# Next scores ahead of P times V in attention, with the layer-norm sizes, statistics and weight-maker loads placed anew

## The chip, the cores and the metric

The kernel runs on one core of one Trainium2 chip. Its engines run side by side, each through its own list of instructions in order, and wait for one another on semaphores: TensorE (PE, matmuls), VectorE (DVE), ScalarE (ACT), GpSimd (POOL) and SyncE (SP, which here only issues DMAs). The metric is the time of one execution in microseconds (us); the median over three runs is given.

## The reference

One decoder block on 8 batches of 256 tokens with 512 features. It is, cut to its core:

```python
x = _layernorm(x + _L0_attn_ref(x, Wq, Wk, Wv, Wo, Wdown, Wup))        # 16 heads of 32, softmax
x = _layernorm(x + _L0_xattn_ref(x, ctx_2048, ctx_2048, decay))        # decayed running sum, no softmax
x = _layernorm(x + _L0_ffn_ref(x, gate_cp, up_cp, down_cp))            # silu(gate) * up, 512 -> 2048 -> 512

# attention: scores = q_r k_r^T * scale; y = softmax(scores) v_r; out = y Wo^T, with q, k, v taken down to rank 32
# xattn: kv = k * v; r_t = decay * r_(t-1) + kv_t along the 256 tokens; out = q * r     (q = x, k = v = ctx)
# ffn: the three weight matrices are splines: each entry is a cubic of the four control points around it
#      inter = silu(x gate_w^T) * (x up_w^T);  out = inter down_w^T
```

## The kernel before, in words

Nothing is left to a scheduler: the order of each engine's instructions is written by hand, in functions named after the engine (pe_batch, act_batch, dve_batch, pool_batch, then pe_step, act_step, dve_step). Most matmuls of float32 data run as three, on a high and a low part (lines 303 to 305), so PE is given much work and the others have parts to cut.

**The batches.** There is one stage for each batch b of 0 to 7, and in it four turns m of four heads each. A turn goes round the engines. PE makes the scores S (L478) and DVE takes the row maximum (dve_max, L821). ACT takes the exponentials with their row sums (act_exp, L665), PE transposes the probabilities (T, L490), and ACT copies one of the four heads' results out of the bank (L677) and DVE three (dve_heads, L835). DVE inverts the row sums (L827) and spreads each over the 32 columns of its head (L830); PE transposes that (R, L498), and ACT copies the result (L680). PE multiplies the probabilities by V (PV, L512), DVE scales the product (dve_y, L785), and ACT and POOL split it into high and low (L673, L921). Between these, PE runs projections for the next turn or batch, the output projection of the batch before, and "jobs" (L1096), which make the feed-forward weights. Also on DVE are, for the batch before: the statistics of the first layer norm (dve_stats with half 0, L795 to L801), the running sum (dve_scan, L896), the maximum that scales the second norm (dve_size, L806 to L810) and that norm's statistics (dve_stats with half 1). POOL answers to each with pool_norm1 (L951 to L957), pool_times (L965), pool_scaled (L972 to L977) and pool_norm2 (L983 to L1002). What pool_norm2 writes is the input of the feed-forward part, x2. SP stores it to memory (sp_store, L1070) and loads it again in the rows that the feed-forward blocks want.

**The feed-forward blocks.** Four blocks n of two batches each, in each eight steps g, one for each eighth of the hidden width: gate and up (pe_gate_up), silu on ACT (L1356), the product on DVE (dve_hm, L1398), its high part on ACT (L1369) and its low part on DVE (dve_hl, L1402), then the down product, which adds up over the steps in four banks. In block 0 the steps also run the last jobs, whose control points POOL loads in eight parts (pool_makers_out 0 to 7, L1150 and L1151), and batch 6's and batch 7's second norms are finished beside them. "Turns" within a step prepare the next block: x2 is loaded by SP (sp_x2in, x_in, L1228), transposed on PE (pe_xt, L1165), turned into features, and these are laid out anew by 16 SP DMAs for each half of a block (sp_features, L1220). In SP's queue stand, one behind the other: the first 16 features of block 0, the store of batch 6, the x_in loads 0 and 1 of block 1, 16 more features of block 0, and the x_in loads 2 and 3 of block 1. x_in loads alternate between two buffers.

A block ends in the step 0 of the next: dve_add (L1408) adds the four banks onto the residual, which POOL had loaded with one DMA of 1 MB (pool_res, L1490). DVE waits for that DMA:

```python
def dve_add(dve, n, t):
    if t == 0:
        dve.wait_ge(s["fres"], 16 * n + 16)
```

The residual of block 0 stands in POOL's list behind the second norm of batch 7. After block 3 come the last norm, on DVE and POOL (L1412 to L1640, L1426), and four output DMAs, issued by POOL (L1482).

## Time and profile before

| | |
|---|---|
| median of 3 runs | 684.94 us (684.87 to 685.0) |
| the profiled execution | 685.51 us, of which its span is 683.7 us |
| busy: PE, DVE, ACT, POOL | 656.8, 449.5, 347.7, 294.3 us (96%, 66%, 51%, 43% of the span) |
| TensorE's granted clock, mean over the span | 0.995 |
| PE on the chain that ended last | 78% |

The busy times are sums over instructions of one engine, so they tell what would be left to do if an engine never waited. The chain that ended last is followed back from the last instruction: the share of an engine there is the time that the end hung on it. The times in the rows below count from the span's start.

### The profile page before, as it was taken

The page shows a single profiled execution, that of the slowest core. Times are in us where ns is not written, and L with a number is a line of the kernel's source. Part 1 is how long each engine was busy: PE and PEld are TensorE (multiplying, and loading weights), DVE is VectorE, ACT ScalarE, POOL GpSimd, SP SyncE. Part 2 cuts the span into 40 slices and gives each one's busy share as a digit, 9 for nine tenths or more (in the row PEclk, how much of TensorE's full clock was granted, in tenths as well). Part 3 has the DMA queues.
Part 4 walks back from the last instruction along what each step waited for, and adds up shares of the span by engine and source line. Part 5 has one row for each costly group of instructions (what it writes and reads, how often), then busy time and mean ns, then how long its engine had stood idle before and what let it go on. Part 6 is the DMA issues. An engine that isn't in the chain of part 4 may idle for free.

```text
span 683.7 us, 12025 instructions
## 1 busy us (share of the span) xinstructions
PE 656.8 (96%) x4312; PEld 533.8 (78%) x4312; DVE 449.5 (66%) x826; ACT 347.7 (51%) x1002; POOL 294.3 (43%) x351
## 2 busy tenths in 40 slices
PE   9999999999999999999988799999999999999993
PEld 9597887878888788788865577888888888888883
DVE  3567687698686877878778688666544555354434
ACT  5566546637466565656667556552334233333230
POOL 1764486886638767594674836100100001000103
PEclk9999999999999999999999999999999999999997
DMA  9621020030220311121112672741193317340301
GB/s 329 221 80 62 1 87 7 2 125 1 94 62 2 133 52 32 63 72 41 40 65 47 159 173 72 210 105 40 35 239 78 81 32 198 72 101 0 124 1 61
DMA packets 22010, 58.06 MB, mean 85 GB/s; under 512 B 4032, under 2 KB 7232, under 8 KB 21056
## 3 DMA queue, kind: packets, MB, share of 16 engines
q1 hardware_dynamic: 16720, 44.45, 22.5%
q0 software_dynamic: 4944, 12.32, 5.9%
q8 instruction: 35, 0.57, 0.3%
q10 hardware_dynamic: 288, 0.52, 0.2%
q14 instruction: 23, 0.19, 0.1%
HBM read 32.11 MB, written 8.39 MB: 59 GB/s over the span
## 4 chain that ended last, share of the span: by engine, by line
PE 78%; DVE 12%; ACT 6%; issue 2%; POOL 1%; DVEq 0%; POOLq 0%; ACTq 0%
PE bank L303 19%; PE bank L305 18%; PE bank L304 18%; PE bank L490 6%; ACT probs L665 5%; PE bank L478 4%; DVE recurrence_T L896 4%; PE bank L512 4%; DVE minus_max L821 3%; PE bank L1191 2%; PE bank L1096 2%; DVE probsT L835 2%; PE bank L529 1%; PE bank L316 1%; PE bank L498 1%
## 5 line engine op out<-in xcount | busy, mean ns | idle before, releaser
L665 ACT ACTIVATE probs<-bank,minus_max 128x256 f32<-128x256 f32 x256 | 117.3, 486 | 23.8 <-DVE minus_max L821 23.8
L303 PE MATMUL bank<-down,hidden_hi_lo 128*128 128x512 f32 x256 | 100.7, 393 | 1.5 <-DVE hidden_hi_lo L1402 1.5
L305 PE MATMUL bank<-down,hidden_hi_lo 128*128 128x512 f32 x256 | 100.5, 392 | 0.0
L304 PE MATMUL bank<-down,hidden_hi_lo 128*128 128x512 f32 x256 | 100.0, 391 | 0.0
L821 DVE TENSOR_REDUCE minus_max<-bank 128x2 f32<-128x512 f32 x128 | 79.3, 681 | 16.3 <-PE bank L478 16.3
L1398 DVE TENSOR_TENSOR hidden<-bank,silu 128x512 f32<-128x512 f32 x64 | 44.1, 689 | 60.9 <-PE bank L305 58.9
L1356 ACT ACTIVATE silu<-bank 128x512 f32<-128x512 f32 x64 | 38.3, 598 | 82.2 <-PE bank L305 81.3
L1402 DVE TENSOR_TENSOR hidden_hi_lo<-hidden,hidden_hi_lo 128x512 fp32r<-128x512 f32 x64 | 45.5, 711 | 40.9 <-ACT hidden_hi_lo L1369 40.8
L490 PE MATMUL bank<-ident,probs 128*128 128x128 f32 x512 | 65.5, 275 | 6.2 <-ACT probs L665 5.9
L1476 POOL TENSOR_TENSOR ffn_var_eps<-ffn_mean_var,constants 128x4 f32<-128x4 f32 x3 | 0.6, 196 | 156.5 <-DVE ffn_mean_var L1418 156.5
L490 PEld LDWEIGHTS bank<-ident,probs 128*128 128x128 f32 x512 | 56.6, 141 | 14.2 <-ACT probs L665 12.0
L1369 ACT CAST hidden_hi_lo<-hidden 128x512 fp32r<-128x512 f32 x64 | 39.8, 622 | 52.3 <-DVE hidden L1398 52.3
L835 DVE COPY probsT<-bank 128x512 f32<-128x512 f32 x96 | 60.1, 680 | 4.8 <-PE bank L490 4.7
L303 PEld LDWEIGHTS bank<-down,hidden_hi_lo 128*128 128x128 f32 x256 | 48.1, 188 | 11.5 <-DVE hidden_hi_lo L1402 1.9
L305 PEld LDWEIGHTS bank<-down,hidden_hi_lo 128*128 128x128 f32 x256 | 48.0, 188 | 10.3
L665 ACT ACTIVATION_READ_ACCUMULATOR probs<-bank,minus_max 128x1 f32 x256 | 55.9, 219 | 0.0
L304 PEld LDWEIGHTS bank<-down,hidden_hi_lo 128*128 128x128 f32 x256 | 48.1, 188 | 9.7
L303 PE MATMUL bank<-xT_hi_lo,wq_hi 128*128 128x256 f32 x128 | 38.7, 303 | 1.1 <-DVE spline_coef_T_down L773 0.4
L303 PE MATMUL bank<-xT_hi_lo,wk_hi 128*128 128x256 f32 x128 | 38.9, 304 | 0.0
L512 PE MATMUL bank<-probsT,V 128*32 128x256 f32 x512 | 36.8, 385 | 0.4 <-ACT inverse_by_query L680 0.4
L478 PE MATMUL bank<-k_heads,q_heads 32*128 32x256 f32 x512 | 36.7, 400 | 0.0
L305 PE MATMUL bank<-xT_hi_lo,wq_lo 128*128 128x256 f32 x128 | 36.1, 282 | 0.0
(170 smaller groups left out, 1610.8 us busy)
## 6 DMA issues: line engine op xcount, KB each, us to landing
features_by_group<-features_by_cell SPq DMA_DIRECT2D x128, 128.0 KB, 2.4
ctx_squared_T<-in_ctxT SPq DMA_DIRECT2D x8, 512.0 KB, 3.3
xres<-in_x SPq DMA_DIRECT2D x8, 512.0 KB, 4.6
x_in<-x SPq DMA_DIRECT2D x16, 256.0 KB, 3.1
x_residual<-x POOLq DMA_DIRECT2D x4, 1024.0 KB, 8.1
out_x<-x_residual POOLq DMA_DIRECT2D x16, 256.0 KB, 2.8
xin_T<-in_xT SPq DMA_DIRECT2D x7, 512.0 KB, 3.9
x<-x_rows SPq DMA_DIRECT2D x7, 512.0 KB, 4.1
```

The lines of the kernel that those rows point to most:

```text
L303: nc.tensor.matmul(out, wh, xh, start=first, stop=False)
L304: nc.tensor.matmul(out, wh, xl, start=False, stop=False)
L305: return nc.tensor.matmul(out, wl, xh, start=False, stop=last)
L478: last = nc.tensor.matmul(S[g][:, t * T:(t + 1) * T], qk[0][at, m, t * P:(t + 1) * P], qk[1][at, m, :], start=True, stop=True)
L490: last = nc.tensor.transpose(S[g][:, kt * T + t * P:kt * T + (t + 1) * P], probs[:, g, t, kt * P:(kt + 1) * P], ident[:])
L512: last = nc.tensor.matmul(MI[g * DH:(g + 1) * DH, 0:T], V[:, kt, h * DH:(h + 1) * DH], probsT[:, g, kt, :], start=kt == 0, stop=kt == TT - 1)
L665: inc(nc.scalar.activation(probs[:, g, t, :], S[g][:, t * T:(t + 1) * T], ACT.Exp, bias=nmax[:, g, t:t + 1], accum_out=rsum[:, t, g:g + 1] ...
L821: inc(nc.vector.tensor_reduce(nmax[:, g, :], S[g][:].rearrange("p (t k) -> p t k", t=TT), AX.X, ALU.max, negate=True), "max")
L835: inc(nc.vector.tensor_copy(probsT[:, g, :, :], S[g][:].rearrange("p (k t) -> p k t", k=2)), "ptv")
L1369: inc(nc.scalar.copy(hid[:, g % 2, 0, j, :], hm[:]), "hh")
L1398: inc(nc.vector.tensor_tensor(hm[:], U[:], sg[:], ALU.mult), "hm")
L1402: inc(nc.vector.tensor_tensor(hid[:, g % 2, 1, j, :], hm[:], hid[:, g % 2, 0, j, :].bitcast(F32), ALU.subtract), "hl")
```

## The change

It has seven parts.

1. In each batch PE issues the scores of turn m+1 ahead of PV of turn m, for m of 0 to 2; DVE takes the maximum of m+1 ahead of scaling y of m, and ACT splits y of m (act_yh) inside the exponentials of m+1, ahead of the last head group.
2. The spreading of the inverse row sums over 32 columns moves from DVE (L830) to ACT (act_wide), in all 32 turns. PE's R waits for ACT then.
3. The running sum of batches 0 to 6 moves on DVE from the last turn (ahead of y of turn 2 and the maximum of turn 3) to turn 2, ahead of the inverse; that of batch 7 moves from inside its batch to after it, and PE's transposes of it (pe_rs) with it.
4. One job more (20 in place of 19) is done ahead of the steps, and step (0,0) keeps one where it had two or three; in it the second half of the hidden width (hm, hl) no longer stands behind a job.
5. On DVE the size of batch 6 moves from batch 7 to after it, and the second norm's statistics of batch 6 from ahead of the steps to the end of step (0,1). For batch 7, the first norm's statistics move from the end of step (0,0) to that of (0,2), the size from (0,2) to (0,5), and the second norm's statistics from (0,3) to (0,7).
6. POOL's list is ordered anew between these and the makers' loads. SP's order stays as it was, up to the end.
7. The last scaling of block 3 moves from DVE to ACT (out = x * rstd - mean * rstd, the second factor made on POOL), and its output DMAs from POOL to SP.

```diff
@@ pe_batch (the same for m = 1, 2)
+
+        pe_s(pe, b, 1)
         if b == 0:
             pe_fold_o(pe, 3)
         pe_pv(pe, b, 0)
-
-        pe_s(pe, b, 1)
@@ act_exp
         for g in range(HG):
+            if m and g == HG - 1:
+                act_yh(act, b, m - 1)
@@ ACT
+    def act_wide(act, b, m):
+        act.wait_ge(s["rinv"], 4 * b + m + 1)
+        wait(act, "r", 4 * b + m)
+        src = rinv[:].rearrange("p t (g o) -> p t g o", o=1).to_broadcast([P, TT, HG, DH])
+        inc(nc.scalar.copy(rwide[:].rearrange("p t (g o) -> p t g o", g=HG), src), "rwide")
+
     def act_heads(act, b, m):
+        act_wide(act, b, m)
@@ dve_inverse
-        wait(dve, "r", 4 * b + m)
+        wait(dve, "rwide", 4 * b + m)
         inc(nc.vector.reciprocal(rinv[:], rsum[:]), "rinv")
-        dve.wait_ge(s["rinv"], 4 * b + m + 1)
-        src = rinv[:].rearrange("p t (g o) -> p t g o", o=1).to_broadcast([P, TT, HG, DH])
-        inc(nc.vector.tensor_copy(rwide[:].rearrange("p t (g o) -> p t g o", g=HG), src), "rwide")
@@ dve_batch
+        dve_max(dve, b, 2)
         dve_y(dve, b, 1)
-        dve_max(dve, b, 2)
         dve_extra(dve, b, 1)
-        if not proj:
-            dve_scan(dve, b, range(2))
+        if proj:
+            dve_scan(dve, b)
         dve_inverse(dve, b, 2)
         dve_heads(dve, b, 2)
-        if proj:
-            dve_scan(dve, b, range(KT))
...
-    AHEAD_JOBS = 2 * NG + 3
+    AHEAD_JOBS = 2 * NG + 4
@@ dve_step
-            if g == 0:
+            if g == 1:
+                dve_stats(dve, B - 2, 1)
+            elif g == 2:
                 dve_stats(dve, B - 1, 0)
-            elif g == 2:
+            elif g == 5:
                 dve_size(dve, B - 1)
-            elif g == 3:
+            elif g == 7:
                 dve_stats(dve, B - 1, 1)
@@ DVE, ahead of the steps
-            dve_stats(dve, B - 2, 1)
...
             dve_job(dve, 2 * NG, X)
+            dve_scan(dve, B - 1)
             dve_r1(dve, B - 1, 0)
             dve_job(dve, 2 * NG + 1, X)
+            dve_size(dve, B - 2)
             dve_r1(dve, B - 1, 1)
             dve_job(dve, 2 * NG + 2, X)
+            dve_job(dve, 2 * NG + 3, X)
@@ POOL, after the batches
+            pool_scaled(pool, B - 2)
+            pool_makers_out(pool, 2)
             pool_norm2(pool, B - 2)
-            pool_makers_out(pool, 2)
+            pool_makers_out(pool, 3)
             pool_norm1(pool, B - 1)
+            pool_makers_out(pool, 4)
             pool_times(pool, B - 1)
-            pool_makers_out(pool, 3)
-            pool_makers_out(pool, 4)
+            pool_makers_out(pool, 5)
+            pool_makers_out(pool, 6)
             pool_scaled(pool, B - 1)
-            pool_makers_out(pool, 5)
+            pool_makers_out(pool, 7)
             pool_norm2(pool, B - 1)
-            pool_makers_out(pool, 6)
-            pool_makers_out(pool, 7)
             pool_res(pool, 0)
```

PE in batch 1, turns 0 and 1, before (T of turn 0, R, PV, then the scores of turn 1 and the first projection):

```order
L490 MATMUL bank<-ident,probs 128x128 x16
L529 MATMUL bank<-ident,recurrence_T 128x128 x4
L498 MATMUL bank<-ident,row_sum_inverse_wide 128x128 x2
L529 MATMUL bank<-ident,recurrence_T 128x128 x4
L402 MATMUL bank<-ident,spline_coef_rows 128x128 x4
L512 MATMUL bank<-probsT,V 32x256 x8
L478 MATMUL bank<-k_heads,q_heads 128x256 x8
L303 MATMUL bank<-xT_hi_lo,wq_hi 128x256
```

and in the change:

```order
L402 MATMUL bank<-ident,spline_coef_rows 128x128 x4
L478 MATMUL bank<-k_heads,q_heads 128x256 x8
L512 MATMUL bank<-probsT,V 32x256 x8
L303 MATMUL bank<-xT_hi_lo,wq_hi 128x256
L304 MATMUL bank<-xT_hi_lo,wq_hi 128x256
```

The eight score matmuls and the eight of PV have changed places; the rest of PE's turn stands as it was.

DVE at the end of step (0,1) in the change (L1139 is the last job's low part, L801 to L807 are the statistics of batch 6, which the line numbers of the change call so, and L1400 begins step (0,2)):

```order
L1117 COPY_PREDICATED weights_now0<-masks_out0,bank7 128x256
L1211 TENSOR_TENSOR features_by_cell<-bank6,features_by_cell 128x512
L1139 TENSOR_TENSOR down2<-weights_now0,down2 128x256
L801 BN_STATS bn_stats<-residual_even 128x6 x2
L805 MEMSET behind 128x1
L807 BN_AGGR mean_var<-bn_stats 128x2 x2
L1400 TENSOR_TENSOR hidden<-bank5,silu 128x512
```

Before, the same statistics stood ahead of all steps:

```order
L1211 TENSOR_TENSOR features_by_cell<-bank5,features_by_cell 128x512
L1211 TENSOR_TENSOR features_by_cell<-bank6,features_by_cell 128x512
L795 BN_STATS bn_stats<-residual_even 128x6 x2
L799 MEMSET behind 128x1
L801 BN_AGGR mean_var<-bn_stats 128x2 x2
L1211 TENSOR_TENSOR features_by_cell<-bank4,features_by_cell 128x512
```

They moved past all of DVE's work for steps (0,0) and (0,1).

POOL at the end of its work for batch 7, before (the end of the second norm of batch 7, makers 6 and 7, and the residual of block 0):

```order
L995 TENSOR_TENSOR rstd_kept<-rstd,keep 128x2
L1002 TENSOR_SCALAR recurrence_plus_one<-residual_odd,mean_var,rstd_kept 128x512 x2
L1150 DMA makers_out0<-in_makers 128x256
L1151 DMA masks_out0<-in_masks 128x256
L1150 DMA makers_out1<-in_makers 128x256
L1151 DMA masks_out1<-in_masks 128x256
L1490 DMA x2_residual<-x2 128x2048
```

and in the change (L977 is the end of pool_scaled of batch 7, L1150 and L1151 load makers 7, L983 to L1002 are the second norm, and L1492 is the residual):

```order
L977 TENSOR_TENSOR eps3<-eps2,constants 128x2
L1150 DMA makers_out1<-in_makers 128x256
L1151 DMA masks_out1<-in_masks 128x256
L983 TENSOR_TENSOR var_eps<-mean_var,eps3 128x2
L985 TENSOR_TENSOR rstd<-var_eps,constants 128x2
L986 TENSOR_SCALAR scaled_size<-size_one 128x2
L988 TENSOR_TENSOR q1<-mean_var,scaled_size 128x2
L990 TENSOR_TENSOR q2<-q1,scaled_size 128x2
L992 TENSOR_SCALAR keep<-q2 128x2
L995 TENSOR_TENSOR rstd_kept<-rstd,keep 128x2
L1002 TENSOR_SCALAR recurrence_plus_one<-residual_odd,mean_var,rstd_kept 128x512 x2
L1492 DMA x2_residual<-x2 128x2048
```

The loads of makers 7 stand behind pool_scaled of batch 7 now, and the residual's directly behind the second norm, which DVE's statistics at the end of step (0,7) release.

## Rows read from the trace of the kernel before

**Rows 1.** Windows: busy us (and instructions) of each engine, granted clock, DMA share, GB/s.

```profile
50.00:350.00 300.00, 295.46 (x2500) 241.51 (x2497) 230.02 (x433) 178.40 (x629) 207.57 (x227) 1.00 0.16 52
350.00:400.00 50.00, 41.17 (x227) 28.80 (x226) 40.25 (x78) 31.55 (x87) 29.50 (x34) 1.00 0.43 113
```

**Rows 2.** Timeline of DVE, batch 4, turn 3: start, us, what, waited for.

```profile
227.11 4.88 DVE L896 TENSOR_TENSOR_SCAN recurrence_T<-decay,ctx_squared_T 128x256 f32<-128x256 f32 x4
```

**Rows 3.** Timeline of PE: turn 3 of batch 0, the first with a scan.

```profile
58.23 1.82 PE L490 MATMUL bank<-ident,probs 128*128 128x128 f32 x12
...
61.49 0.38 PE L498 MATMUL bank<-ident,row_sum_inverse_wide 128*128 128x128 f32 x2
```

**Rows 4.** Timeline of PE: turn 3 of batch 6, the last of seven.

```profile
321.44 2.22 PE L490 MATMUL bank<-ident,probs 128*128 128x128 f32 x16
324.20 0.38 PE L498 MATMUL bank<-ident,row_sum_inverse_wide 128*128 128x128 f32 x2
```

**Rows 5.** Timeline of PE: a turn without a scan, batch 4, turn 1.

```profile
213.56 1.91 PE L490 MATMUL bank<-ident,probs 128*128 128x128 f32 x16
...
216.01 0.39 PE L498 MATMUL bank<-ident,row_sum_inverse_wide 128*128 128x128 f32 x2
```

**Rows 6.** Timeline of DVE: two of batch 7's scans.

```profile
351.90 1.27 DVE L896 TENSOR_TENSOR_SCAN recurrence_T<-decay,ctx_squared_T 128x256 f32<-128x256 f32 x2
```

**Rows 7.** Timeline of DVE, steps (0,0) and (0,1).

```profile
385.36 1.27 DVE L795 BATCH_NORM_STATS2 bn_stats<-residual_odd 128x6 f32<-128x512 f32 x2
...
393.33 1.50 DVE L1402 TENSOR_TENSOR hidden_hi_lo<-hidden,hidden_hi_lo 128x512 fp32r<-128x512 f32 x1 [0.32 <-ACT hidden_hi_lo L1369]
...
397.12 0.41 DVE L1139 TENSOR_TENSOR down<-weights_now,down 128x256 fp32r<-128x256 f32 x1
```

**Rows 8.** Timeline of POOL: the second norm of batch 6.

```profile
379.00 0.19 POOL L983 TENSOR_TENSOR var_eps<-mean_var,eps 128x2 f32<-128x2 f32 x1
...
382.02 4.18 POOL L1002 TENSOR_SCALAR x_rows<-residual_even,mean_var,rstd_kept 128x512 f32<-128x512 f32 x2
```

**Rows 9.** Timeline of SP's queue, 372.4 to 381.5 us: features of block 0.

```profile
372.44 8.79 SPq L1220 DMA_DIRECT2D features_by_group<-features_by_cell  x14
```

**Rows 10.** DMA issues of 404.9 to 409.5 us: KB each, median us to landing.

```profile
x_in<-x SPq DMA_DIRECT2D x2, 256.0 KB, 3.4
makers_out<-in_makers POOLq DMA_DIRECT2D x1, 128.0 KB, 3.2
```

**Rows 11.** Timeline of PE, step (0,3): transposes of x_in 2, block 1.

```profile
411.98 0.60 PE L1165 MATMUL bank<-ident,x_in 128*128 128x128 f32 x4
```

**Rows 12.** Timeline of DVE: the last job's low part in step (0,5).

```profile
438.49 0.42 DVE L1139 TENSOR_TENSOR down<-weights_now,down 128x256 fp32r<-128x256 f32 x1 [0.47 <-ACT down L1124]
```

**Rows 13.** Timeline of POOL: the scaling of batch 7.

```profile
408.73 3.34 POOL L972 TENSOR_SCALAR residual_odd<-residual_odd,scale 128x512 f32<-128x512 f32 x2 [3.02 <-DVE scale L810]
```

**Rows 14.** Timeline of PE: the first job with makers 7.

```profile
445.93 0.50 PE L1096 MATMUL bank<-spline_coef_T_down,makers_out 128*128 128x256 f32 x2
```

**Rows 15.** Timeline of DVE: end of step (0,7), start of step (1,0).

```profile
457.97 0.69 DVE L1211 TENSOR_TENSOR features_by_cell<-bank,features_by_cell 128x512 fp32r<-128x512 f32 x1
...
462.10 1.44 DVE L1408 TENSOR_TENSOR x_residual<-bank,x_residual 128x512 f32<-128x512 f32 x2
464.24 0.69 DVE L1398 TENSOR_TENSOR hidden<-bank,silu 128x512 f32<-128x512 f32 x1 [0.69 <-PE bank L305]
```

**Rows 16.** The residual's four DMAs (source view of L1490).

```profile
DMA to landing us min/median/max: 5.0/8.1/9.2
```

**Rows 17.** Timeline of PE, step (1,1): up product of its first half.

```profile
467.47 0.39 PE L303 MATMUL bank<-features_by_group,spline_coef_T_up 128*128 128x512 f32 x1
```

**Rows 18.** Windows at the end, columns as in rows 1.

```profile
676.00:677.00 1.00, 0.00 (x0) 0.00 (x0) 0.92 (x3) 0.00 (x0) 0.40 (x1) 0.84 0.00 0
```

**Rows 19.** Timeline of PE: its first work.

```profile
1.50 6.32 PE L316 MATMUL bank<-ident 128*128 128x128 f32 x28 [1.50 <-POOL ident L1603]
```

**Rows 20.** Timeline of all engines, the last output.

```profile
677.58 2.34 POOL L1482 DMA_DIRECT2D out_x<-x_residual  x4
```

More of the change, by code:

```diff
@@ L279, in program @@
              "fres xt fxh fxl f fh fl w wa ws wh wl wld "
-             "g u silu hm hh hl hused d add bn mv ve rstd yout out moments").split()
+             "g u silu hm hh hl hused d add bn mv ve rstd yout out moments nm last").split()
     s = {n: sem(f"s_{n}") for n in names}
@@ L819, in dve_max @@
         for g in range(HG):
+            if b == 0 and m == 1 and g == 2:
+                dve_weight_lo(dve, "o", MT - 1)
             dve.wait_ge(s["s"], 16 * b + 4 * m + g + 1)
@@ L849, in dve_batch @@
         if b == 0:
-            for m in range(MT):
+            for m in range(MT - 1):
                 dve_weight_lo(dve, "o", m)
+        dve_max(dve, b, 1)
         dve_y(dve, b, 0)
-        dve_max(dve, b, 1)
         dve_extra(dve, b, 0)
@@ L888, in dve_batch, with dve_scan @@
             dve_extra(dve, b, 3)
-    def dve_scan(dve, b, part):
-        if 0 in part:
-            dve.wait_ge(s["csq"], 2 * b + 2)
-            wait(dve, "rs", 2 * b)
-        for k in part:
+    def dve_scan(dve, b):
+        dve.wait_ge(s["csq"], 2 * b + 2)
+        wait(dve, "rs", 2 * b)
+        for k in range(KT):
             inc(nc.vector.tensor_tensor_scan(rsT[:, k, :], dec[:, k:k + 1].to_broadcast([P, T]),
@@ L1040, in pool_batch @@
             pool_spline(pool, b, 3)
-        if post:
+        if post and b < B - 1:
             pool_scaled(pool, b - 1)
@@ L1254, in pe_down @@
             if n == 0:
-                pe.wait_ge(s["wld"], 2 * JT * g + 1)
+                wait(pe, "wld", 2 * JT * g)
+                pe.wait_ge(s["wl"], AHEAD_JOBS)
         if g == 0 and n == 0:
@@ L1304, in job_of @@
     def job_of(n, g, k):
-        i = AHEAD_JOBS + (2 * JT * g - 2 + k if g else k)
-        return i if n == 0 and i < NJOB and (g or k < 2) else None
+        i = AHEAD_JOBS + (2 * JT * g - 3 + k if g else k)
+        return i if n == 0 and i < NJOB and (g or k < 1) else None
     def pe_fill(pe, n, g, k):
@@ L1434, in dve_step @@
         dve_turn(dve, n, g, 0)
-        dve_fill(dve, n, g, 0)
-        if ends:
-            dve_add(dve, n - 1, 1)
-        dve_fill_lo(dve, n, g, 0)
         if before(n, g):
+            dve_fill(dve, n, g, 0)
+            if ends:
+                dve_add(dve, n - 1, 1)
+            dve_fill_lo(dve, n, g, 0)
             dve_fill(dve, n, g, 1)
@@ L1549, in _ @@
                 act_batch(act, b)
-            act_fh(act, 0, 0, B_)
-            act_fh(act, 0, 1, C_)
-            act_rs1(act, B - 1)
-            act_fh(act, 0, 2, A_)
-            act_fh(act, 0, 3, B_)
+            for q, out in enumerate((B_, C_, A_, B_)):
+                act_fh(act, 0, q, out)
             act_job_hi(act, 2 * NG - 1)
@@ L1561, in _ @@
                     act_step(act, n, g)
+            for t in range(BT):
+                act.wait_ge(s["nm"], t + 1)
+                inc(nc.scalar.activation(res[:, t, :], res[:, t, :], ACT.Identity, bias=fnm[:, t:t + 1], scale=frstd[:, t:t + 1]), "yout")
         @block.vector
@@ L1640, in _ @@
                 inc(nc.gpsimd.tensor_tensor(frstd[:, t:t + 1], fve[:, t:t + 1], half[:, 2, 0:1], ALU.pow), "rstd")
-            for t in range(BT):
-                pool_out(pool, NB - 1, t)
-            pool.wait_ge(s["out"], 16 * BT * NB)
+                pool.wait_ge(s["rstd"], NB + t)
+                inc(nc.gpsimd.tensor_scalar(fnm[:, t:t + 1], fmv[:, t, 0:1], frstd[:, t:t + 1], -1.0, ALU.mult, ALU.mult), "nm")
+            pool.wait_ge(s["out"], 16 * BT * (NB - 1))
         @block.sync
@@ L1691, in _ @@
                         sp_features(sp, n, g, c)
+            for t in range(BT):
+                sp.wait_ge(s["yout"], BT * (NB - 1) + t + 1)
+                inc(sp.dma_start(out_v[:, BT * (NB - 1) + t, :], res[:, t, :]), "last", 16)
+            sp.wait_ge(s["last"], 16 * BT)
     late.close()
```

71 lines of the change are left out of this document (32 added, 39 removed).

## The prediction

> **What bounds the kernel now.** I read the windows first, since the mean over the span mixes two kinds of work. From 50 to 350 us, the batches, PE is busy for 295.46 of 300 us; from 350 to 400, where the batches turn into feed-forward steps, for 41.17 of 50 [rows 1]. So in the batches there are some 4.5 us in all that a better order could give back and at the turn about 9; in the feed-forward steps PE hardly pauses, so whatever makes it wait there is added to the end in full. Then I read PE's timeline for the places where the 4.5 us lie, and the timelines of DVE, POOL and SP's queue from 370 to 470 us for what each loads, and how long ahead of its reader.
>
> **Part 1 to 3, the batches.** The lost time lies in turn 3. There DVE runs the scans, 4.88 us for four [rows 2], and only behind them y of turn 2 and the maxima of turn 3, so ACT's exponentials and PE's transposes come late. From the start of the transposes to R takes 3.26 us in batch 0 [rows 3] and 2.76 in batch 6 [rows 4], where a turn without a scan takes 2.45 [rows 5]. Over the seven batches the excess comes to 6.1 us by those distances (.8, 1.5, 1.5, 0, 1.0, 1.0, .3), and with the starts that are late too I count 6.9. The change puts the scans in turn 2, behind the maxima, where they delay only the inverse row sums of that turn. In other turns PE works through, so that scores earlier by a microsecond give nothing there.
>
> What can be lost again: a scan takes .64 us where POOL stands (1.27 for two [rows 6]) and 1.22 in the batches [rows 2]. Four fast ones end before the exponentials do, four slow ones about 2 us after, and R's inverse, which now passes DVE and then ACT, waits for them. I take 1.2 us lost in all, which gives **-5.7**. The ends: -6.9 with nothing lost, +3 if all seven are slow and PE has no cover (some 1.4 us each). The spreading itself, moved to ACT, lies beside PE's projections in all 32 turns and costs nothing there; without them R would come later by its length in each.
>
> By the Trainium skill ("SBUF — State Buffer", section "Who interferes with whom") a VectorE instruction with two inputs in SBUF contends with a GpSimd instruction that reads SBUF, and who comes second waits. The two durations of the scan fit that; by the rule alone every new place beside POOL's work would be slow, which is the third rival below.
>
> **Part 4, the turn into the steps.** The scans and size of batch 7 now stand ahead of the first step, but in steps (0,0) and (0,1) hm and hl no longer queue behind jobs, and one low part that took 1.50 us beside POOL [rows 7] loses that neighbour. I follow both and get the end of DVE's step (0,1), before 397.53 (397.12 + .41 [rows 7]), at 395.0 in the old frame (the attention gain apart): **2.5 us** earlier; at least 0, since the added scans are as long as what is taken out.
>
> **Part 5 and 6, x2 of batch 6.** Its statistics now stand at the end of that step. From 395.0 on: 1.65 for statistics (1.27 [rows 7]) and aggregation, 7.2 for POOL's second norm (379.00 to 386.20 [rows 8]), which gives 403.9; then, in SP's order, the store (.33 and its wait), two x_in loads, sixteen feature DMAs and only then x_in 2. At .63 each (8.79 for 14 [rows 9]) the features take 10 us, so x_in 2 is issued at about 415.5, and lands 3.4 us later [rows 10], at 419.0. PE reached its transposes at 411.98 [rows 11], so it is late by **7.0** us, the 2.5 already used up in it. Before, the sixteen went one by one as they were made, while PE worked. PE stands first for x_in 0, which is issued at 404.3 and has landed at 407.7, some 5 us behind its place on PE (the transposes of x_in 0 come 7.2 us ahead of those of x_in 2), and then for x_in 2. Ends: 6 with a landing 1 us shorter, 9.5 with no gain at the turn.
>
> **Makers 7.** The size of batch 7 moves to the end of DVE's step (0,5), before 438.91 [rows 12]. About 1.6 for it, 3.34 and about .75 of small operations for POOL's scaling [rows 13], then the load, which stands behind it now, and 3.2 to its landing [rows 10]: 447.8. The job that reads it came at 445.93 [rows 14]: **+1.9**, .7 to 3 with the landing.
>
> **The residual.** This is the largest term. The second norm's statistics of batch 7 stand at the end of step (0,7), before 458.66 [rows 15]. Then 1.65 for them, 7.2 for POOL's norm [rows 8], 467.5, and only there POOL issues the 1 MB residual, which takes 8.1 us to land (5.0 to 9.2 [rows 16]): 475.6. DVE's first add needs it, and DVE is in order, so behind it stands hm of the step's second half. Two adds take 1.44 and hm .69 [rows 15]; so PE, which needs hm's release at 467.47 [rows 17], goes on at 477.8: **+10.3**, from +7.3 to +11.5 with the landing. Before, nothing of batch 7's that came later than step (0,3) stood ahead of this load.
>
> The Trainium skill ("DMA: Bandwidth & Descriptors", section on the anatomy of a SWDGE DMA) fits a transfer's time as 2.0 us plus bytes over 436 GB/s, 4.4 us for 1 MB by that estimate, and the term would be +6.6. None of this kernel's four residual loads was as short, so the row decides; the short landing is in the second rival.
>
> **The clock.** It was full until PE ended, and fell after: .84 in 676 to 677 [rows 18], when PE had no work left. Two long pauses (5 and 10 us) may let it fall in the same way, and PE then starts again at half speed. No row prices the return. The nearest is PE's first work, 28 matmuls in 6.0 us [rows 19], .21 each where transposes of that size take .12 [rows 5]: 2.7 us more (other operands, so an upper end). From 0 to 2.7 for each pause; I take half, **+2.7** for the two.
>
> **Part 7, the end.** Four output DMAs were issued by POOL one behind the other, over 2.34 us from 677.58 [rows 20], and the last data was ready .6 after that start. With SP issuing each as it is ready, and one small operation more on POOL, the last goes out about 1.6 us earlier: **-1.6** (-1.2 to -2.2).
>
> **Sum.** -5.7 + 7.0 + 1.9 + 10.3 + 2.7 - 1.6 = +14.6. The profiled execution took 685.51, so 700.1; the median of the runs is .57 lower, so I say **699.5 us**.
>
> **The rivals.**
> 1. *The loads come in time* (faster). If x_in 2 and the residual were on the chip when PE and DVE want them, only the gains are left: -5.7 - 2.5 - 1.6 = -9.8, 675.1 us. It decides at an issue of the residual by 457 us (467.5 less hm, adds and landing), 10 us ahead of the place in POOL's list. For it speaks only that I may misjudge where statistics of the half end; against it the order itself. .05.
> 2. *They come late, but land fast, and the clock holds*: residual 5.0 (+7.3), x_in 2 at +6.0, makers +1.2, no clock: -5.7 + 6 + 1.2 + 7.3 - 1.6 = +7.2, **692.1**. For it: the four landings differ by 4 us among themselves, and nothing says which the first will be in its new place. .22.
> 3. *Scans held by POOL in their new place*: attention +3 in place of -5.7, the rest as forecast: +23.3, **708.2**. For it 1.22 us in rows 2; against it that POOL has pauses in each turn. .12.
> 4. *The new order in the batches does nothing* (PE's other work was the bound, or ACT's added copy eats the gain): 0 in place of -5.7: **705.2**. For it PE's 295 of 300. .13.
>
> The forecast has .48 and its own range of 696 to 703. **How the numbers follow.** Only rival 1 is faster. The range has to hold the forecast and rivals 2 and 4; rival 1 and most of rival 3 are left out: 691 to 707. This measurement tells some .2%, 1.4 us, from no change. Faster: rival 1 and a little for terms that shrink together, .07; same .03; slower .90.
>
> **What would show it.** In the new profile: PE's distance from T to R in turn 3 back at 2.45 us in all seven batches (part 3 right). PE's transposes of x_in 2 waiting for SP's DMA, with sixteen feature issues ahead of it in the queue; PE idle for about 10 us at the first steps of block 1, with DVE's first add released by the residual's DMA, and the granted clock below 1.00 behind it; the last output issued by SP within 1 us of the last scaling. The prediction is wrong if x_in 2 is issued before its transposes' turn comes, or the residual is issued by 457 us, or if PE's order had other work to fill these waits: its list is in order, so I see none.

## The result and the profile after

The change is slower: a median of **693.99 us** (692.13 to 697.41, 4 runs) against 684.97 before, ratio 1.0138 with a 95% interval of [1.0098, 1.0177]. Forecast were 699.5 and a range of 691 to 707. The runs of the change lie 5 us apart, those of before .2. The profile shows the fastest of them: 692.13 us, span 690.3, which is 6.6 us more than the span before. The medians lie 9.0 us apart, so 2.4 us of the difference stand in neither profile.

The windows of the new profile (columns as in [rows 1]) show where:

```profile
50.00:350.00 300.00, 295.28 (x2559) 244.63 (x2558) 212.85 (x417) 196.62 (x696) 213.08 (x235) 1.00 0.17 55
350.00:400.00 50.00, 39.16 (x195) 29.54 (x193) 32.92 (x64) 26.18 (x60) 18.20 (x24) 0.96 0.34 82
400.00:450.00 50.00, 44.93 (x210) 36.64 (x209) 32.07 (x66) 26.32 (x59) 15.86 (x19) 0.97 0.48 109
450.00:500.00 50.00, 40.18 (x177) 32.57 (x177) 24.13 (x47) 15.20 (x29) 8.36 (x12) 0.90 0.38 95
```

In the same 300 us of batches PE starts 2559 instructions where it started 2500 [rows 1]. The busy time is no larger, since the time of a matmul in these records reaches to its modelled end: progress is read from instructions, or from the time at which a landmark is reached. From 350 us on PE stands, and the granted clock is below 1.00. The view of PE's waits (us in all, times, longest) names for what:

```profile
PE bank L303 <- DVE hidden L1400: 9.8, 1, 9.8
PE bank L1096 <- DMA makers_out<-in_makers: 7.1, 2, 5.9
PE bank L1165 <- DMA x_in<-x: 3.7, 1, 3.7
PE bank L1165 <- DVE x2T_hi_lo L1178: 2.5, 1, 2.5
```

The first is the wait for hm behind the residual's add, the second that for makers 3 (5.9) and makers 7 (1.2), the third x_in 2. The fourth, at 346 us in batch 7, comes from a move that the list of the change's parts leaves out: DVE makes the low part of the transposed x2 behind the maxima of turn 3 and y of turn 2, where it stood ahead of them; the kernel before has no such wait. Now the chain of the first three, from the timelines. DVE's step (0,1) ended at 383.61, batch 6's statistics follow, POOL's second norm ended at 392.7, and SP's queue reads:

```profile
392.69 0.33 SPq L1070 DMA_DIRECT2D x<-x_rows  x1
393.11 1.21 SPq L1228 DMA_DIRECT2D x_in<-x  x2
394.37 10.54 SPq L1220 DMA_DIRECT2D features_by_group<-features_by_cell  x16
404.95 0.58 SPq L1228 DMA_DIRECT2D x_in<-x  x1
```

Sixteen features stand ahead of x_in 2, as forecast (10.5 us for 10 worked out). The view of DMA issues from 404.9 to 411.5 us shows the landing behind them, 6.2 us where 3.4 stands in [rows 10]:

```profile
x_in<-x SPq DMA_DIRECT2D x2, 256.0 KB, 6.2
```

The sixteen features alone do not explain that. The first sixteen of block 0 went out as closely (SP's queue, and the DMA issues of 357 to 367.6 us), and landed in 2.3 us:

```profile
357.18 10.26 SPq L1220 DMA_DIRECT2D features_by_group<-features_by_cell  x16
features_by_group<-features_by_cell SPq DMA_DIRECT2D x16, 128.0 KB, 2.3
```

Those from 394.37 on took 6.6 (DMA issues of 394.4 to 404.9), and x_in 0 and 1, which stand ahead of them, 6.3 already (393 to 394):

```profile
features_by_group<-features_by_cell SPq DMA_DIRECT2D x16, 128.0 KB, 6.6
x_in<-x SPq DMA_DIRECT2D x2, 256.0 KB, 6.3
```

What is different at 393 us is that the store of 512 KB, two x_in loads and two loads of POOL with 128 KB each go out within 1.8 us, and the features follow without a pause.

On PE (timeline) the job of makers 3, whose load stands on POOL behind the same norm, waits first, then the transposes of x_in 2, and in step (1,1) the up product (start, us, what, and in brackets the idle time before it with what ended it):

```profile
398.06 0.77 PE L1096 MATMUL bank<-spline_coef_T_down,makers_out 128*128 128x256 f32 x2 [5.92 <-DMA makers_out<-in_makers]
411.23 0.66 PE L1165 MATMUL bank<-ident,x_in 128*128 128x128 f32 x4 [3.68 <-DMA x_in<-x]
446.51 0.48 PE L1096 MATMUL bank<-spline_coef_T_down,makers_out 128*128 128x256 f32 x2 [1.18 <-DMA makers_out<-in_makers]
477.83 0.80 PE L303 MATMUL bank<-features_by_group,spline_coef_T_up 128*128 128x512 f32 x1 [9.82 <-DVE hidden L1400]
```

The last row names DVE's hm, but DVE stands for a DMA itself. Its timeline and POOL's show the chain of the forecast (statistics, norm, residual, add):

```profile
459.07 1.27 DVE L801 BATCH_NORM_STATS2 bn_stats<-residual_odd 128x6 f32<-128x512 f32 x2
...
475.89 1.29 DVE L1410 TENSOR_TENSOR x_residual<-bank,x_residual 128x512 f32<-128x512 f32 x2 [13.17 <-DMA x_residual<-x]
477.09 0.68 DVE L1400 TENSOR_TENSOR hidden<-bank,silu 128x512 f32<-128x512 f32 x1
```

```profile
463.82 4.16 POOL L1002 TENSOR_SCALAR recurrence_plus_one<-residual_odd,mean_var,rstd_kept 128x512 f32<-128x512 f32 x2
467.93 0.61 POOL L1492 DMA_DIRECT2D x_residual<-x  x1
```

Issued at 467.93 (467.5 worked out), added from 475.89 (475.6), and PE goes on at 477.83 (477.8). The windows around it show the clock, which is .50, the lower of its two levels, from 471 until 481, three of these microseconds with PE at work. It was .50 from 396 until 402 too, around the end of the wait for makers 3 (first row):

```profile
398.00:399.00 1.00, 0.94 (x4) 0.85 (x5) 0.00 (x0) 0.13 (x1) 0.00 (x0) 0.50 1.20 311
470.00:471.00 1.00, 0.00 (x0) 0.00 (x0) 0.00 (x0) 0.00 (x0) 0.00 (x0) 0.89 0.89 184
471.00:472.00 1.00, 0.00 (x0) 0.00 (x0) 0.00 (x0) 0.00 (x0) 0.00 (x0) 0.50 0.98 395
480.00:481.00 1.00, 1.00 (x3) 0.79 (x3) 0.95 (x2) 0.02 (x1) 0.00 (x0) 0.50 1.03 209
481.00:482.00 1.00, 1.00 (x6) 0.76 (x4) 0.37 (x1) 0.60 (x1) 0.00 (x0) 0.99 1.07 234
```

The ledger of the span, by landmarks of both traces, forecast beside it. The first landmark reads so in the timelines of PE before and in the change:

```profile
335.30 0.38 PE L498 MATMUL bank<-ident,row_sum_inverse_wide 128*128 128x128 f32 x2
324.60 0.38 PE L498 MATMUL bank<-ident,row_sum_inverse_wide 128*128 128x128 f32 x2
```


| stretch | forecast | measured |
|---|---|---|
| up to R of turn 0, batch 7 (335.30 to 324.60) | -5.7 | -10.7 |
| from there to the transposes of x_in 2 (411.98 to 411.23) | +7.0 | +9.95 |
| to the job of makers 7 (445.93 to 446.51) | +1.9 | +1.3 |
| to the up product of step (1,1) (467.47 to 477.83) | +10.3 | +9.8 |
| half clock behind it, up to the next transposes (481.93 to 493.81) | +2.7 | +1.5 |
| to PE's last matmul (673.38 to 683.55) | 0 | -1.7 |
| to the end (683.7 to 690.3) | -1.6 | -3.6 |
| sum | +14.6 | +6.6 |

### The profile page after: what moved, and what is told of

The parts are those of the page before. It is cut to its first block, busy times and chain, and to the rows that moved or that the text cites. A ratio compares the mean times of both kernels' runs of the same rounds, so it can differ in the third digit from the quotient of the medians.

```text
span 690.3 us, 12061 instructions
## 1 busy us (share of the span) xinstructions
PE 650.0 (94%) x4312; PEld 534.8 (77%) x4312; DVE 419.6 (61%) x789; ACT 360.2 (52%) x1038; POOL 291.3 (42%) x352
## 4 chain that ended last, share of the span: by engine, by line
PE 83%; DVE 5%; ACT 3%; POOL 3%; DMA 2%; issue 2%; SPq 2%; DVEq 0%; POOLq 0%; ACTq 0%
PE bank L303 20%; PE bank L305 19%; PE bank L304 19%; PE bank L490 8%; PE bank L478 5%; PE bank L512 4%; PE bank L1191 2%; PE bank L1096 1%; SPq L1220 1%; DMA x_residual<-x 1%; ACT probs L667 1%; PE bank L498 1%; PE bank L402 1%; DMA x_in<-x 1%; PE bank L529 1%
## 5 line engine op out<-in xcount | busy, mean ns | idle before, releaser
L1400 DVE TENSOR_TENSOR hidden<-bank,silu 128x512 f32<-128x512 f32 x64 | 44.1, 689 | 57.9 <-PE bank L305 56.0
L490 PE MATMUL bank<-ident,probs 128*128 128x128 f32 x512 | 61.8, 273 | 1.1 <-ACT probs L667 1.1
L303 PEld LDWEIGHTS bank<-down,hidden_hi_lo 128*128 128x128 f32 x256 | 48.6, 190 | 10.6 <-DVE hidden_hi_lo L1404 1.3
L305 PEld LDWEIGHTS bank<-down,hidden_hi_lo 128*128 128x128 f32 x256 | 48.5, 190 | 10.4
L304 PEld LDWEIGHTS bank<-down,hidden_hi_lo 128*128 128x128 f32 x256 | 48.7, 190 | 9.2
L921 POOL TENSOR_TENSOR yT_lo<-heads_out,yT_hi 128x256 fp32r<-128x256 f32 x24 | 20.0, 832 | 57.7 <-ACT yT_hi L675 57.7
```

Source lines behind the costliest of these rows:

```text
L303: nc.tensor.matmul(out, wh, xh, start=first, stop=False)
L304: nc.tensor.matmul(out, wh, xl, start=False, stop=False)
L305: return nc.tensor.matmul(out, wl, xh, start=False, stop=last)
L490: last = nc.tensor.transpose(S[g][:, kt * T + t * P:kt * T + (t + 1) * P], probs[:, g, t, kt * P:(kt + 1) * P], ident[:])
L1400: inc(nc.vector.tensor_tensor(hm[:], U[:], sg[:], ALU.mult), "hm")
```

## The experiments

The theory: the change has a gain in the batches and at the end, and loses more than that to loads that are issued late, behind batch 6's and batch 7's statistics. The rivals: the waits pass on to other loads when these come early, or the gains come back as waits later. First the two chains were moved forward, one by one and together.

**r1_residual.**

```diff
-            elif g == 5:
+            elif g == 3:
                 dve_size(dve, B - 1)
-            elif g == 7:
+            elif g == 5:
                 dve_stats(dve, B - 1, 1)
```

> Of the change only the places of batch 7's size (end of step (0,3) in place of (0,5)) and second norm's statistics (end of (0,5) in place of (0,7)) are moved back, which lets the residual's load go out some 20 us earlier. If late loads make the time: PE's wait of 9.8 us at the first steps of block 1 is gone, the 1.5 us at half clock behind it and the 1.2 us for makers 7 too, so about 681 us. If the wait only passes on to another load (rival): PE waits as long somewhere within the next 20 us, and the time stays above 690.

Measured: 683.29 us (682.01 to 684.04), ratio to before .9972 [.9962, .9982], 10.7 us less than the change and 2.3 above the 681 expected. The waits for hm and for makers 7 are gone, and PE's long waits from 350 to 500 us are the first chain alone:

```profile
PE bank L1165 <- DMA x_in<-x: 5.5, 1, 5.5
PE bank L1096 <- DMA makers_out<-in_makers: 4.5, 1, 4.5
```

Its profile has the clock at .50 behind both of these, and behind the 2.5 us for x2T_hi_lo, where it held in the profile of the change. Two numbers of a table turn the change from slower to .3% faster than before. The rival falls.

**r2_x2.**

```diff
-            if g == 1:
+            if g == 0:
                 dve_stats(dve, B - 2, 1)
```

> Only the second norm's statistics of batch 6 move from the end of step (0,1) to that of (0,0), about 9 us earlier; all else as in the change. If SP's chain behind them makes PE stand: the waits for makers 3 (5.9 us) and x_in 2 (3.7) shrink to under 1 us in all, and some 1 us at half clock goes, about 683 us. If the feature DMAs themselves are the limit (rival): x_in 2 stays late by 3 us or more, and the time is 687 or above.

Measured: 687.96 us (685.23 to 690.12), 6.0 less than the change where 11 were expected. That is a time of the rival's, but not for its reason: the waits for makers 3 and x_in 2 are gone, so the features were no limit of their own. But the statistics, now at the end of step (0,0), made a job wait 1.89 us, and the clock fell behind it (timeline and windows):

```profile
379.54 0.50 PE L1096 MATMUL bank<-spline_coef_T_down,makers_out 128*128 128x256 f32 x2 [1.89 <-DVE weights_now L1117]
```

```profile
380.00:381.00 1.00, 1.00 (x6) 0.82 (x5) 0.86 (x2) 0.83 (x2) 0.89 (x2) 0.88 0.00 0
381.00:382.00 1.00, 1.00 (x4) 0.81 (x3) 0.84 (x2) 0.95 (x3) 1.00 (x1) 0.50 0.00 0
```

In the second of these microseconds PE is as busy as in the first, at half the clock, and starts four matmuls in place of six; .50 holds up to 384. There are also 1.4 us for another load of makers and, at 350 to 353 us, .50 behind the wait for x2T_hi_lo. So the cause held, and the size was off by these; the 1.89 us are of the edit's own making.

**r3_both**, both edits together.

> Both moves. If the two late chains are all that the change loses, what is left are its gains, 12.2 us up to the last turn, 1.8 at the turn into the steps and 3.6 at the end, about 668 us. If the gains in the batches come back as waits later (rival): 675 us or more.

Measured: 674.48 us (673.44 to 676.83), ratio .9849 [.9826, .9872]; just under the rival's 675, some 6 above what the gains alone would give. It still waits for x_in 2 (2.3 us) and has the 1.89 us of r2_x2, and in its profile the clock falls behind the first and behind the 2.5 us for x2T_hi_lo. With the 2.3 and the 1.9 us these two falls are what its profile shows for the 6; the long waits do not come back elsewhere, and the chain of batch 6 is still late.

**best1**, on r3_both: in batch 7 the low part of x2 stands ahead of the maxima of turn 3 again, and one x_in load ahead of the last features.

```diff
             for c in range(CELLS):
+                if c == CELLS - 1:
+                    sp_x2in(sp, 1, 2)
                 for g in range(QUAD, NG):
                     sp_features(sp, 0, g, c)
...
-                for t in range(2, BT):
+                for t in range(2 if n > 1 else 3, BT):
@@ dve_batch
         dve_heads(dve, b, 2)
+        if not proj:
+            dve_x2l(dve, 0, 0, B_)
+            dve_x2l(dve, 0, 1, C_)
         dve_max(dve, b, 3)
         dve_y(dve, b, 2)
-        if not proj:
-            dve_x2l(dve, 0, 0, B_)
-            dve_x2l(dve, 0, 1, C_)
```

> r3_both with two more edits: in batch 7 DVE makes the low part of the transposed x2 ahead of the maxima of turn 3 again, and SP issues x_in 2 of block 1 ahead of the last four feature DMAs of block 0. If r3_both still loses PE's waits for x2T_hi_lo (2.5 us) and x_in (2.3 us, with some half clock behind it), both go: about 668 to 669 us. If the feature DMAs in the queues delay x_in 2 by themselves (rival), its wait stays near 2 us and the time is 671 or more.

Measured: 673.14 us (672.11 to 674.58), ratio .9826 [.9807, .9844]. A miss: both waits went, and little came of it. The 2.5 us turned into shorter waits of PE's transposes and 1.4 for ACT's spreading, with R of turn 3 at 352.53 where r3_both has 352.87; the job's 1.89 us stayed, now with half clock behind it (381 to 384 us; in r3_both the clock held there), and a wait of 1.3 for a makers' load came up.

Next the parts of the attention, each taken back alone from r3_both. The landmark is R of turn 0 in batch 7, which repeats within .6 us between kernels with the same batches (324.45 to 325.03); it is compared with r3_both's, 324.46.

**e_scan**, the running sums back in turn 3:

```diff
-        if proj:
-            dve_scan(dve, b)
         dve_inverse(dve, b, 2)
         dve_heads(dve, b, 2)
+        if proj:
+            dve_scan(dve, b)
```

> r3_both with the running sums of batches 0 to 6 back in turn 3, ahead of the maxima. If the seven turns 3 are what the scans cost, PE's R of turn 0 in batch 7 (324.6 us in the change) comes some 6 us later, and the seven distances from T to R are again 2.45 to 3.9 us. Rival, that the new order of scores and PV alone covers the scans: under 2 us later.

Measured: R at 333.15, 8.7 us later (682.14 us, one run). The turns 3 are the cause, as forecast: measured from R of turn 2, the seven of them take 8.6 us longer than in r3_both. That is more than the 6.3 that the seven had gained; this run does not separate why (y of turn 2 now stands behind the maxima too).

**e_swap**, PV ahead of the scores again, in all three turns:

```diff
-        pe_s(pe, b, 2)
         pe_pv(pe, b, 1)
+        pe_s(pe, b, 2)
```

> r3_both with PE's PV of a turn ahead of the scores of the next again (DVE and ACT as in the change). If the .2 to .4 us that each turn 1 and 2 gained come from DVE's casts of the spline weights, which free PE's bank and stand behind the maxima, that is from earlier scores, then PE's gaps there return, and R of turn 0 in batch 7 is some 4 us later. Rival, that only DVE's order gave it: within 1 us of 324.6.

Measured: R at 333.96, 9.5 us later where 4 were expected (685.5 us, one run), of which 2.2 in batch 0. The gap on PE is the expected one, but longer than before the change (.51 for .18): on DVE, y now stands behind the maxima and so behind the scores. The timeline of the kernel before has it in batch 1, turn 1:

```profile
79.05 0.35 PE L303 MATMUL bank<-xT_hi_lo,wq_hi 128*128 128x256 f32 x1 [0.18 <-DVE spline_coef_T_gate L773]
```

and that of e_swap at the same place:

```profile
80.29 0.36 PE L303 MATMUL bank<-xT_hi_lo,wq_hi 128*128 128x256 f32 x1 [0.51 <-DVE spline_coef_T_gate L779]
```

In the change there is none. In the kernel before, this matmul starts .45 us behind its predecessor (78.60) and the next .20 behind it, where their neighbours follow at .12; so the place costs .4, which is all that this turn gained. Six such waits of .5 us stand in e_swap for DVE's casts of the spline weights and six of .3 for the jobs' selected weights: both stand on DVE behind the maxima, so they come as early as the scores do. The counterpart, PE's new order with y ahead of the maxima on DVE as before, was not run.

**e_yh**, ACT's high part of y ahead of the exponentials again:

```diff
-            if m and g == HG - 1:
-                act_yh(act, b, m - 1)
@@ act_batch (turns 0 to 2 alike)
         act_extra(act, b, 0)
+        act_yh(act, b, 0)

         act_exp(act, b, 1)
```

> r3_both with ACT's high part of y back ahead of the exponentials of the next turn. If ACT then stands at y behind PV while the next scores' maxima are ready, exponentials and transposes come later: R of turn 0 in batch 7 more than 1 us after 324.5. Rival: y is there early enough in either place, within .5 us.

Measured: R at 334.71, 10.3 us later (689.13 us, one run). ACT's timeline shows it standing for y, with the exponentials of the next turn right behind:

```profile
209.14 0.41 ACT L673 CAST yT_hi<-heads_out 128x256 fp32r<-128x256 f32 x1 [2.95 <-DVE heads_out L792]
```

**e_wide**, the spreading back on DVE:

```diff
-        act_wide(act, b, m)
@@ dve_inverse
-        wait(dve, "rwide", 4 * b + m)
+        wait(dve, "r", 4 * b + m)
         inc(nc.vector.reciprocal(rinv[:], rsum[:]), "rinv")
+        dve.wait_ge(s["rinv"], 4 * b + m + 1)
+        src = rinv[:].rearrange("p t (g o) -> p t g o", o=1).to_broadcast([P, TT, HG, DH])
+        inc(nc.vector.tensor_copy(rwide[:].rearrange("p t (g o) -> p t g o", g=HG), src), "rwide")
```

> r3_both with the spreading of the inverse row sums back on DVE. If it lay beside PE's projections on either engine, R of turn 0 in batch 7 stays within .5 us of 324.6, and the whole within 1 us of r3_both's profile. Rival, that DVE was the engine that bounded the turns: 2 us or more later.

Measured: R at 328.52, 4.1 us later, and 681.02 us in all, 6.5 above r3_both's median (one run). This is the rival's side. Half of the 4.1 us are many small delays, the other half is one place in batch 6, where PE waits for the spreading behind a scan:

```profile
306.82 0.44 PE L498 MATMUL bank<-ident,row_sum_inverse_wide 128*128 128x128 f32 x2 [1.88 <-DVE row_sum_inverse_wide L837]
```

DVE's timeline has the reason there, one copy of 3.15 us behind the scans:

```profile
300.07 3.42 DVE L898 TENSOR_TENSOR_SCAN recurrence_T<-decay,ctx_squared_T 128x256 f32<-128x256 f32 x4
303.41 0.17 DVE L834 RECIPROCAL row_sum_inverse<-row_sum 128x8 f32<-128x8 f32 x1
303.62 3.15 DVE L837 COPY row_sum_inverse_wide<-row_sum_inverse 128x256 f32<-128x256 f32 x1
```

POOL runs its two product instructions (L967) from 304.07 to 306.60, and the copy ends with them. The other 31 copies on DVE took .29 to 1.29 us, those on ACT .39 to .47 in all 32 turns of the change.

By the Trainium skill ("SBUF — State Buffer", section "Who interferes with whom") a VectorE copy may use a mode that shares ports with GpSimd, and one of the two then waits for the whole of the other, while ScalarE has ports of its own. The length of the copy and the even times on ACT agree with it. By their starts the copy came .45 us ahead of the products (POOL was issuing a DMA then) and still ended behind both; why it was the one to wait, no run shows.

The four pieces lose 8.7, 9.5, 10.3 and 4.1 alone, 32.6 in all, where the batches gained 10.7: they do not add. Each of these edits leaves an order in which the other three no longer fit, so its loss is not what that part would bring on the kernel before.

**best2.** The change, with r1_residual's two numbers, and batch 6's whole chain earlier.

```diff
@@ dve_batch
         dve_inverse(dve, b, 3)
+        if not proj:
+            dve_size(dve, b - 1)
@@ DVE, ahead of the steps
-            dve_size(dve, B - 2)
             dve_r1(dve, B - 1, 1)
             dve_job(dve, 2 * NG + 2, X)
+            dve_stats(dve, B - 2, 1)
@@ dve_step
-            if g == 1:
-                dve_stats(dve, B - 2, 1)
-            elif g == 2:
+            if g == 2:
@@ POOL
-        if post and b < B - 1:
+        if post:
             pool_scaled(pool, b - 1)
...
-            pool_scaled(pool, B - 2)
-            pool_makers_out(pool, 2)
             pool_norm2(pool, B - 2)
+            pool_makers_out(pool, 2)
```

> The change, with batch 7's size and second statistics earlier as in r1_residual, and the whole chain of batch 6 earlier: its size in DVE's idle 2 us behind the inverse of turn 3 in batch 7, POOL's scaling in batch 7, its statistics behind the job ahead of the last one before the steps, POOL's second norm ahead of makers 2. If lateness of batch 6's chain is what r2_x2 and r3_both still paid (the wait for x_in 2, the statistics in front of a step's work, half clock), no load is waited for and the time is about 669 us. If the short pauses of PE at the turn are the cause by themselves (rival), 672 to 674 as r3_both and best1.

Measured: **670.01 us** (669.51 to 670.38), ratio .9773 [.9756, .9789]. The clock is 1.00 in each window from 50 to 500 us, the runs agree within .9 us, and PE's longest waits from 350 to 500 us are short:

```profile
PE bank L1098 <- DVE weights_now L1119: 1.5, 3, 0.7
PE bank L1098 <- DMA makers_out<-in_makers: 1.4, 1, 1.4
PE bank L303 <- ACT silu L1359: 1.2, 1, 1.2
```

The expected time came, though one load of makers is still waited for. The pause of 2.5 us for x2T_hi_lo is still there, ahead of them, and the clock holds in this profile. In r3_both it fell behind the same pause (timelines of PE and windows, r3_both first):

```profile
348.72 1.94 PE L1165 MATMUL bank<-ident,x_in 128*128 128x128 f32 x8 [2.54 <-DVE x2T_hi_lo L1178]
349.00:350.00 1.00, 1.00 (x6) 1.00 (x5) 0.54 (x3) 1.00 (x6) 0.73 (x1) 0.50 0.00 0
348.71 1.23 PE L1167 MATMUL bank<-ident,x_in 128*128 128x128 f32 x8 [2.55 <-DVE x2T_hi_lo L1180]
349.00:350.00 1.00, 1.00 (x11) 0.82 (x9) 0.55 (x3) 1.00 (x6) 0.73 (x1) 1.00 0.00 0
```

PE's order up to there is the same in both, so the length of the pause does not settle whether the clock falls, and part of what best2 gains on r3_both may be that it held here. The change and e_tail also held it there, r1_residual and r2_x2 did not.

**best3**, best2 with the low part of x2 ahead of the maxima (the second edit of best1's diff).

> best2, with the low part of the transposed x2 ahead of the maxima of turn 3 in batch 7 again. Theory: PE's pause of 2.5 us there gives way to several shorter ones, and R of turn 3 is no earlier (in best1 it was not), so the time stays within 1 us of best2's 670.0. Rival: the pause was a loss of its own, and 2 us go: 668.

Measured: 669.9 us (669.8 to 670.23), ratio .9776 [.976, .9793]: the same. From R of turn 0 to R of turn 3 batch 7 takes 27.64 us in best2 and 27.68 in best3, so that pause lies on a chain of exponentials that is as long without it.

**e_tail and e_tail_sp**, the end of r3_both. In the first the last scaling is on DVE and the last outputs on POOL again; in the second the scaling is on DVE and the outputs stay on SP.

```diff
+                if t:
+                    dve_out(dve, NB - 1, t - 1)
+            dve_out(dve, NB - 1, BT - 1)
...
-                inc(nc.scalar.activation(res[:, t, :], res[:, t, :], ACT.Identity, bias=fnm[:, t:t + 1], scale=frstd[:, t:t + 1]), "yout")
@@ e_tail alone
+            for t in range(BT):
+                pool_out(pool, NB - 1, t)
...
-                inc(sp.dma_start(out_v[:, BT * (NB - 1) + t, :], res[:, t, :]), "last", 16)
```

> r3_both with the last scaling on DVE and the last four output DMAs on POOL, as before the change. From PE's last matmul to the end of the span the kernel before took 10.3 us and the change 6.75, so this one should again take 10.3 and be some 3.6 us slower than r3_both (677 to 678). By the prediction's term it would be 1.6 us slower (about 675.5).

> r3_both with the last scaling on DVE as before, but the last output DMAs on SP as in the change. If the queue is what the end gained by (POOL issues one behind the other, and its transfers land later), PE's last matmul to the end takes about 7.3 us, ACT's scaling being worth .5. If ACT's scaling was the gain (rival), about 9.5.

Measured: e_tail 677.3 us (676.48 to 677.39), 2.8 above r3_both's median, though the kernel before measured 685.74 beside it and 684.95 beside r3_both, so the landmark says more: from PE's last matmul to the end it takes 10.3 us (664.36 to 674.7), r3_both 6.7 (664.87 to 671.6). e_tail_sp takes 7.3 (664.21 to 671.5; 673.29 us, one run). So 3.0 of the 3.6 us are the queue and .6 is ACT's scaling. In the DMA issues of the last stretch, of the change as of r3_both, an output lands 2.0 us after its issue, where POOL's took 2.8 before:

```profile
out_x<-x_residual SPq DMA_DIRECT2D x4, 256.0 KB, 2.0
```

## Why the prediction came out as it did

It was right in the sign, in the range, and in the chain of each late load; it was 5.5 us too high, because it took the gains too small. By the two profiles it was 8.0 too high (+14.6 for +6.6); the other 2.5 are where the profiled executions lie among their runs. That it came so near is in part luck, as x_in 2 was later than worked out by 3 us, against the gains.

**Parts 1 to 3, -5.7, measured -10.7.** The turns 3 were sized rightly: by R of turn 3 against the turn before, the seven batches gained .8, 1.6, 1.6, 0, .9, 1.0 and .3, 6.3 in all where 6.1 stood in the text, and T to R is 2.44 us in all seven of the change (58.06 to 60.50 in batch 0, 311.05 to 313.49 in batch 6). Two steps failed. "In other turns PE works through, so that scores earlier by a microsecond give nothing there": turns 1 and 2 gained .2 to .4 each, 3.6 in all in batches 1 to 6, since PE had small gaps there that the four scores' maxima on DVE set (e_swap brings them back). The premise that the batches had only "some 4.5 us in all" to give, from PE's 295.46 busy us of 300, fell with it: 10.7 came, with 295.28 busy, so the busy time did not show the gaps. And the 1.2 us that slow scans were to lose were not lost: four scans took 3.3 to 3.4 us in their new place in most batches, between the 2.5 and the 4.88 of [rows 6] and [rows 2].

**The spreading on ACT, "costs nothing".** Nearly right as to its cost: R waits for it by .4 us once. What the text left out is what the move is worth: on DVE the spreading would have stood in the way of the new order (e_wide, 4.1 us), for 3.15 us at the place where it met POOL's products.

**Part 4, -2.5, measured -3.2** from R of batch 7 to DVE's end of step (0,1), some of it inside batch 7 already.

**x2 of batch 6, +7.0, measured +9.95.** The order in SP's queue and the times of its issues were right. Mis-sized was x_in's landing, 6.2 for 3.4, so [rows 10], from a queue with pauses, was the wrong row to take. Neither the features nor their pace delay it by themselves (2.3 us at 357 us); in the change they follow on a store and four loads, and x_in 0 and 1 were as late ahead of them. Where they come with pauses behind the same store and loads, as in best2 (13.6 us for sixteen), x_in 2 landed in 2.7; with twelve of them ahead, close together, in best1, in 6.6. These rows fit a backlog that has no time to run off; no run changes it alone. PE stood first for makers 3, not for x_in 0, since that load waits behind the same norm; the text had not followed POOL's list that far. It made no difference to the sum, as x_in 2 came last.

**Makers 7 and residual, +1.9 and +10.3, measured +1.3 and +9.8.** Step by step as written; r1_residual takes both away and the time with them. Makers 7 landed in 2.5 where 3.2 was taken, the residual in 7.9, near the 8.1 of [rows 16].

By the Trainium skill's fit ("DMA: Bandwidth & Descriptors", section on the anatomy of a SWDGE DMA) the estimate was 4.4; no load of this kind here was so short, 5.1 to 7.9 in the change.

**The clock, +2.7, measured +1.5.** It fell in both long waits. The first fall cost nothing by itself, since PE had to wait for x_in 2 anyway; the second cost 1.5, beside the 1.35 taken for each. That the price came near is luck: it was read from PE's first work [rows 19], and the windows of that stretch, 1 to 8 us, grant 1.00, so the row is not one of half clock. What the text left out is that the stretch at the turn has pauses of 1.9 to 2.5 us behind which the clock fell in some runs, r1_residual, r2_x2 and r3_both among them. It goes with the spread of the change's runs: their mean granted clock was .984 in the one of 692.13 us, .982 in the two of 694 and .980 in the one of 697.41. Where it fell in the longer ones is not shown, as only the first was profiled.

**The end, -1.6, measured -3.6.** The term counted the issues and left out what lies behind them. From PE's last matmul to the end of the last issue took 6.5 us before and 4.7 in the change, near the 1.6 forecast; the other 1.7 came behind the issue, where the landing alone is .8 shorter. e_tail_sp shows that the queue was the larger part.

**Left open.** Between the first transposes of block 2 and the end of PE's work the change lost nothing and won 1.7 us (11.9 behind at 493.81, 10.2 at 683.55). No wait of PE accounts for it, but its pace does: some 750 matmuls of 128x512 start .2271 us apart in the mean where it was .2293 before. The stretch takes 189.7 to 190.1 us in every profiled kernel with the change and 191.45 in the one of before. What sets the pace is not shown.

Of the rivals, the second came nearest in time (692.1), but not by its reasons: the landing was not short and the clock fell. The first is refuted by the profile after: both loads were waited for. So is the fourth, since the batches gained; and the third, since the scans took at most 3.4 us in their new place.

## What to carry to other kernels

When statistics move back on one engine, follow what stands behind them in every queue up to its reader: here two numbers in DVE's order decided some 11 us through POOL's norm, POOL's DMA and an add that held DVE. A better order in one stage is worth reading for its small gaps as well, where a bank is released by work that stands behind the thing that moves; four parts that fit one another made 10.7 us together, and taking back any one of them cost 4.1 to 10.3. And a landing time is taken from a row whose queue is as full as the one that is predicted, the price of a clock from a row that was granted that clock.

## What the runs showed of the hardware

- 256 KB loads landed in 6.2 us behind sixteen feature DMAs of 128 KB issued every .66 us right behind a store and four loads, and in 3.4 [rows 10] or 2.7 (best2) where the features came with pauses. Sixteen features as close together, with nothing ahead of them, landed in 2.3 us each, behind that store and those loads in 6.6.
- Outputs of 256 KB landed in 2.0 us when SP issued them and 2.8 when POOL did; together with the issue, the end of the kernel took 7.3 and 10.3 us.
- The granted clock went to .50 behind a pause of PE of 1.89 us in r2_x2 (381 us) and best1, and held behind the same pause in r3_both. Behind the same pause of 2.5 us, with the same work before it, it fell in r1_residual, r2_x2 and r3_both and held in the change, best2 and e_tail. In the change it was .50 from 471 to 481 us.
- One 128x256 copy on DVE took 3.15 us beside two products on POOL (the other 31 of its kind .29 to 1.29), and .39 to .47 us on ACT.
- Four scans took 2.4 to 2.5 us where POOL stood, 2.9 to 3.4 in their new place, and 4.0 to 5.7 beside POOL's work in the old one.
